# Half of an exact norm moved into an attention whose input norm is folded, a triangular inverse's first level at the loop body's end, and GpSimd's first products between level masks

## The diff under test

The means are taken out of `Wc_down` in the setup, so that the latent attention takes the residual without its norm. The reciprocal deviation multiplies the keys' rows (`k_nat`) and the values on VectorE and the softmax's exponent on ScalarE; the keys go through a transpose. The second half of the exact norm of the coming group (rows 2 and 3 of each four) keeps its quotient in the mixture, one expert later, and its remainder and last steps stand in the second attention. Half of the decay exponential moves from the third attention to behind the last norm. The first level of the inverse (`first_level`) stands at the end of the body (and once ahead of the loop). GpSimd makes the first slice's 22 products between the level masks instead of behind them, two more links ahead of the router's weights, and it waits for the exact norm ahead of the last slice's products.

```diff
 # GpSimd
-            link(pool.tensor_copy(Wkr[:, :, :], Wkv[:, 0:HD].unsqueeze(1).broadcast_to([P, HPC, HD])))
...
+                pool.wait_ge(moved_next, nth(it, 16, 16))
                 for l in range(1, LEVELS):
+                    chain_products(pool, link, src, 0, LEVEL_PRODUCTS[l - 1], LEVEL_PRODUCTS[l])
...
-                pool.wait_ge(moved_next, nth(it, 16, 16))
-                chain_products(pool, link, src, 0)
...
-                chain_links(pool, link, 1, 0, 4)
+                chain_links(pool, link, 1, 0, ROUTER_LINKS)
...
                 pool.wait_ge(S["g_w"], at(it, "g_w", 1))
-                chain_links(pool, link, 1, 4, 16)
+                chain_links(pool, link, 1, ROUTER_LINKS, 16)
                 chain_products(pool, link, src, 2)
                 chain_links(pool, link, 2, 0, 2)
 
+                chain_links(pool, link, 2, 2, 16)
                 pool.wait_ge(x_norm, nth(it, 1, 1, 2))
-                chain_links(pool, link, 2, 2, 16)
-                pool.wait_ge(S["xT_dve"], at(it, "xT_dve", 4))
                 chain_products(pool, link, src, 3)
 # ScalarE
-                            if a_no == 2:
+                            if a_no > 0:
                                 if v == 0:
-                                    act.wait_ge(S["hl_fix"], at(it, "hl_fix", 6 * 4 + 6))
+                                    act.wait_ge(S["hl_fix"], at(it, "hl_fix", 6 * (a_no + 2) + 6))
                                 act.activation(Ssb[:, v % 4], Ssb[:, v % 4], ACT.Exp, scale=rstd[:, v // 4:v // 4 + 1]).then_inc(S["p_exp"], 1)
...
-                half_rstd(3)
                 xT_copy(3)
+                half_rstd(3, 0, 1)
                 act.wait_ge(S["lat_psum"], at(it, "lat_psum", 1))
                 act.activation(latT, bank[2][:, :], ACT.Copy).then_inc(S["lat"], 1)
+                half_rstd(3, 1, 2)
 # TensorE
-                keep_busy(MIX_FILL, 2)
-                to_features(3)
+                residual_features(3, 4, MIX_FILL, 2)
...
-                mm(bank[3][:, :], Wkr[:, :, :].rearrange("p a b -> p (a b)"), latT, start=True, stop=True).then_inc(S["k_psum"], 1)
+                for g in range(G):
+                    ins = mm(bank[7][:, g * 2 * HD:(g + 1) * 2 * HD], latT[:, g * P:(g + 1) * P], Wkv[:, :], start=True, stop=True)
+                ins.then_inc(S["v_psum"], 1)
                 for c in range(C):
                     mm(bank[4 + c][:, :], Wqu[:, c * P:(c + 1) * P], latT, start=True, stop=True).then_inc(S["q_psum"], 1)
+                pe.wait_ge(S["k_rows"], at(it, "k_rows", 1))
                 for g in range(G):
-                    ins = mm(bank[2][:, g * HD:(g + 1) * HD], latT[:, g * P:(g + 1) * P], Wkv[:, HD:2 * HD], start=True, stop=True)
-                ins.then_inc(S["v_psum"], 1)
+                    ins = tr(bank[3][:, g * P:(g + 1) * P], k_nat[:, g].rearrange("p a b -> p (a b)"), ident[:, :])
+                ins.then_inc(S["k_psum"], 1)
                 pe.wait_ge(S["q"], at(it, "q", 4))
-                pe.wait_ge(S["v"], at(it, "v", 4))
                 attention(1, True, 1, Wcp)
 # VectorE
+            def exact_rest(m, part, b):
+                quo, quo_p, quo_e, quo_h, quo_l = quotients[m]
+                q, n, last, op = ((quo_h, 7, quo_p, SUB), (quo_h, 8, quo_e, ADD), (quo_l, 7, quo_e, ADD), (quo_l, 8, quo_e, ADD))[part]
+                step(stt(out=quo_e[:, b, :], in0=q[:, b, :], scalar=row[:, n, 2 * m + b:2 * m + b + 1], in1=last[:, b, :], op0=MUL, op1=op))
...
+            def first_level(it, a):
+
+                for h in range(DH):
+                    dve.wait_ge(S["G_psum"], nth(it, 2, h + 1, a))
+                    dve.wait_ge(S["dec_beta"], nth(it, 2, h + 1, a))
+                    dve.tensor_tensor(MT[:, h, :], bank[4 + h][:, :], decb[:, h, :], ALU.mult).then_inc(S["MT"], 1)
...
+                            if a_no == 1 and u % 2:
+                                exact_rest(1, u // 4, u // 2 % 2)
...
-                            if a_no == 2 and b >= 2:
-                                for part in range(5 * (b - 2), 5 * (b - 1)):
+                            if a_no == 1 and b == 2:
+                                exact_difference(1)
+                            if a_no == 1 and b == 3:
+                                exact_last(1)
+                            if a_no == 2 and b == 3:
+                                for part in range(5):
                                     decay_exponential(part)
...
                     if e == 2:
-                        exact_norm(0)
-                        exact_quotient(1)
+                        exact_difference(0)
+                        exact_last(0)
                     if e == 3:
                         key_rows(it, 1, xn_next)
-                        exact_rest(1)
-                        exact_norm(1)
-
-                layer_norm(3, xres, lambda m: mixture_norm(m) if m else None)
+                        exact_quotient(1)
+
+                mixture_norm(1)
+                half_stats(3, 0, xres)
                 xT_copy(3)
+                half_stats(3, 1, xres)
+                half_root(3, 0)
+                half_root(3, 1)
                 beta_rows(it, 1)
+                wait("v_psum", 3)
+                kv = bank[7][:, 0:G * 2 * HD].rearrange("p (g d) -> p g d", d=2 * HD)
+                dve.tensor_tensor(k_nat, kv[:, :, 0:HD].unsqueeze(2).broadcast_to([P, G, HPC, HD]),
+                                  rstd[:, :].unsqueeze(2).unsqueeze(3).broadcast_to([P, G, HPC, HD]), ALU.mult).then_inc(S["k_rows"], 1)
...
                 xT_copy(5)
+                for part in range(5, 10):
+                    decay_exponential(part)
...
+                first_level(it, 1)
...
-MIX_FILL = 16
+MIX_FILL = 14
+ROUTER_LINKS = 6
+PRODUCTS = 22
+LEVEL_PRODUCTS = (0, 4, 4, 8, 14, 19, 22)
```

More of the change, by code:

```diff
@@ L209, in decoder_kernel @@
         att = cut(12, 2, NH, HD)
+        k_nat = cut(16, G, HPC, HD)
         attT = cut(9, C, N)
@@ L241, in decoder_kernel @@
         sq = cut(21, G, D)
-        quo, quo_p, quo_e, quo_h, quo_l = (unit(u, lo, 2 * D).rearrange("p (b d) -> p b d", d=D) for u, lo in ((21, 0), (21, 512), (22, 0), (22, 512), (1, 512)))
+        quotients = [[unit(u, lo, 2 * D).rearrange("p (b d) -> p b d", d=D) for u, lo in places]
+                     for places in (((21, 0), (21, 512), (22, 0), (22, 512), (1, 512)), ((5, 0), (5, 512), (6, 0), (4, 512), (16, 512)))]
         lan = sb("lan", [P, G, RUN])
@@ L388, in _, with chain_products, product @@
             exchange_decays(NIT + 1)
-        def chain_products(eng, link, src, j):
-            tt = eng.tensor_tensor
+        def chain_products(eng, link, src, j, first=0, last=PRODUCTS):
+            tt, count = eng.tensor_tensor, [0]
+            def product(*operands, known=False):
+                if first <= count[0] < last:
+                    link(tt, *operands, known=known)
+                count[0] += 1
             xs = src[:, :, j * SLICE:(j + 1) * SLICE]
[L395 to L398, removed]
+            product(sl_t[:, :, :], xs, splitter[:, :].unsqueeze(2).broadcast_to([P, G, SLICE]), ALU.mult)
+            product(sl_h, sl_t[:, :, :], xs, ALU.subtract)
+            product(sl_h, sl_t[:, :, :], sl_h, ALU.subtract)
+            product(sl_l, xs, sl_h, ALU.subtract)
             for h in range(DH):
                 w, wh, wl = (d[:, h, j * SLICE:(j + 1) * SLICE].unsqueeze(1).broadcast_to([P, G, SLICE]) for d in (dw[0], dw[1], dw[2]))
-                link(tt, sp_p[:, h], xs, w, ALU.mult)
-                link(tt, sp_e[:, h], sl_h, wh, ALU.mult, known=True)
-                link(tt, sp_e[:, h], sp_e[:, h], sp_p[:, h], ALU.subtract)
+                product(sp_p[:, h], xs, w, ALU.mult)
+                product(sp_e[:, h], sl_h, wh, ALU.mult, known=True)
+                product(sp_e[:, h], sp_e[:, h], sp_p[:, h], ALU.subtract)
                 for a1, b1 in ((sl_h, wl), (sl_l, wh), (sl_l, wl)):
-                    link(tt, sl_t[:, :, :], a1, b1, ALU.mult, known=b1 is wl and a1 is sl_h)
-                    link(tt, sp_e[:, h], sp_e[:, h], sl_t[:, :, :], ALU.add)
+                    product(sl_t[:, :, :], a1, b1, ALU.mult, known=b1 is wl and a1 is sl_h)
+                    product(sp_e[:, h], sp_e[:, h], sl_t[:, :, :], ALU.add)
+            assert count[0] == PRODUCTS, count[0]
         def chain_links(eng, link, j, first, last):
@@ L552, in _, with link @@
             with pool.Fori(0, NIT) as it:
+                linked = [0]
+                def link(operation, *operands, known=False, behind=0):
+                    if linked[0] > behind and not known:
+                        pool.wait_ge(chain_step, nth(it, CHAIN_STEPS, linked[0] - behind))
+                    operation(*operands).then_inc(chain_step, 1)
+                    linked[0] += 1
+                src = xn_next[:, :, :]
+                pool.wait_ge(moved_next, nth(it, 16, 16))
                 for l in range(1, LEVELS):
```

(73 more changed lines are left out.)

7 lines of the change are left out of this document (3 added, 4 removed).

## The computation

```python
x = x + delta_rule(_layernorm(x))             # 2 heads of 128, chunks of 64, a triangular solve each
x = x + cross_attention_tanh(_layernorm(x), ctx)
x = x + mixture_top2_of_4(_layernorm(x))       # hidden 512, layer norms inside and behind it
x = x + latent_attention(_layernorm(x))        # the second attention
x = x + cross_attention(_layernorm(x), ctx)
x = x + mixture_top2_of_8(_layernorm(x))       # hidden 128, gelu

# delta_rule, the decays:
log_decay = -jnp.exp(A_log) * jax.nn.softplus(x @ W_alpha.T + dt_bias)
L_mask = jnp.tril(jnp.exp(jnp.tril(cum[..., :, None] - cum[..., None, :])))
A = solve_triangular(eye - M, eye, lower=True, unit_diagonal=True)

# latent_attention:
latent = x @ Wc_down                           # 256 -> 128
q = (latent @ Wq_up).reshape(Bsz, Tlen, 16, 16)
kv = latent @ Wkv_up                           # one key and one value head of 16 for all 16 heads
k, v = kv[..., :16], kv[..., 16:]
att = softmax(where(causal, q @ k.T / 4, -inf))
y = (att @ v).reshape(Bsz, Tlen, 256) @ Wc_proj
```

## The kernel as it stood

| | |
|---|---|
| time, median of 3 | 5926.64 us (5919.98 to 5928.34) |
| profiled execution | 5926.71 us, its span 5925.0 us |
| TensorE busy | 4872.4 us, 82% |
| VectorE busy | 4148.9 us, 70% |
| ScalarE busy | 2292.7 us, 39% |
| GpSimd busy | 3821.2 us, 64% |
| chain that ended last | TensorE 52%, VectorE 25%, issue 10%, ScalarE 7%, GpSimd 3%, DMA 2% |

### One profiled run, no edit

One profiled execution on the slowest core, in us unless ns is written; L12 is line 12 of the kernel. 1 busy time (PEld: TensorE's weight loads), 2 busy tenths in 40 slices (PEclk: granted clock), 3 DMA queues, 4 the chain that ended last, 5 costly groups with the idle time before them and its releaser, 6 DMA issues.

```text
span 5925.0 us, 105693 instructions
## 1 busy us (share of the span) xinstructions
PE 4872.4 (82%) x28358; PEld 3170.5 (54%) x28358; DVE 4148.9 (70%) x11598; ACT 2292.7 (39%) x4416; POOL 3821.2 (64%) x10626
## 2 busy tenths in 40 slices
PE   1078888988888888888888888888888889888888
PEld 0055655646565565656546565564656556465655
DVE  5857676776767667676766767676676767667686
ACT  0033434444334444433444443444434344443344
POOL 1168485775848577584866848476684857758475
PEclk7589999999999999999999999998999999999999
DMA  3000000000000000000000000000000000000000
GB/s 84 5 12 8 19 1 23 5 8 20 8 20 1 16 12 8 20 5 23 1 12 16 8 20 1 23 5 8 20 8 20 1 23 5 8 20 8 12 1 15
DMA packets 61969, 79.06 MB, mean 13 GB/s; under 512 B 11168, under 2 KB 53808, under 8 KB 61232
## 3 DMA queue, kind: packets, MB, share of 16 engines
q1 hardware_dynamic: 52784, 62.42, 3.2%
q10 hardware_dynamic: 8448, 8.39, 0.4%
HBM read 45.04 MB, written 8.46 MB: 9 GB/s over the span
## 4 chain that ended last, share of the span: by engine, by line
PE 52%; DVE 25%; issue 10%; ACT 7%; POOL 3%; DMA 2%; SPq 1%; DVEq 0%; POOLq 0%; ACTq 0%
PE bank L1058 6%; PE bank L1072 6%; PE bank L1151 5%; PE bank L1082 4%; PE bank L982 3%; PE bank L989 3%; PE bank L1184 3%; PE bank L1104 2%; PE bank L1064 2%; PE bank L1091 2%; POOL arena L560 2%; DVE arena L1877 2%; ACT arena L756 1%; PE bank L1169 1%; ACT arena L743 1%
## 5 line engine op out<-in xcount | busy, mean ns | idle before, releaser
L1742 DVE TENSOR_REDUCE smax<-bank 128x4 f32<-128x512 f32 x768 | 525.2, 684 | 161.1 <-PE bank L1064 121.1
L739 ACT ACTIVATE arena<-bank 128x512 f32<-128x512 f32 x768 | 455.6, 593 | 426.0 <-PE bank L1072 424.4
L1746 DVE TENSOR_TENSOR arena<-bank,smax 128x512 f32<-128x512 f32 x768 | 531.2, 692 | 26.4
L1072 PE MATMUL bank<-ident,arena 128*128 128x128 f32 x3072 | 484.6, 280 | 34.1 <-ACT arena L732 19.4
L1151 PE MATMUL bank<-w,arena 128*128 128x512 f32 x1024 | 499.7, 620 | 14.0 <-DVE arena L1686 14.0
L1058 PE MATMUL bank<-arena 64*128 64x512 f32 x1536 | 452.3, 667 | 64.8 <-DVE arena L1916 27.2
L560 POOL TENSOR_TENSOR arena<-arena,levmask 128x512 f32<-128x512 f32 x192 | 256.8, 1353 | 362.1 <-PE bank L982 237.4
L1082 PE MATMUL bank<-arena 128*32 128x128 f32 x6144 | 327.5, 284 | 190.8 <-ACT arena L743 190.8
L1072 PEld LDWEIGHTS bank<-ident,arena 128*128 128x128 f32 x3072 | 346.3, 141 | 228.6 <-ACT arena L732 90.0
L1184 PE MATMUL bank<-w,arena 128*128 128x256 f32 x2048 | 454.2, 380 | 13.9 <-ACT arena L793 13.9
L494 POOL TENSOR_TENSOR arena<-arena 128x1024 f32<-128x1024 f32 x17 | 32.2, 1896 | 645.9 <-DVE y_nat L1533 645.8
(11 more groups left out here) (427 smaller groups left out, 11906.5 us busy)
## 6 DMA issues: line engine op xcount, KB each, us to landing
arena<-in_x_dram SPq DMA_DIRECT2D x35, 512.0 KB, 3.6
xn_next<-arena SPq DMA_DIRECT2D x17, 512.0 KB, 2.9
arena<-cum_dram SPq DMA_DIRECT2D x17, 512.0 KB, 3.7
arena<-in_ctx_dram SPq DMA_DIRECT2D x16, 512.0 KB, 3.6
out_dram<-arena ACTq DMA_DIRECT2D x16, 512.0 KB, 3.2
xn<-xn_next SPq DMA_DIRECT2D x15, 512.0 KB, 2.9
w<-in_L_ffn_w_dram SPq DMA_DIRECT2D x8, 512.0 KB
w<-in_L_ffn_w_dram SPq DMA_DIRECT2D x1, 1024.0 KB
```

What stands on the lines that cost most here:

```text
L739: act.activation(PT[:, v % 2], bank[3 + v % 2][:, :].rearrange("p (h q) -> p h q", h=QH), ACT.Copy).then_inc(S["pt"], 1)
L1072: ins = tr(bank[3 + v % 2][:, j * P:(j + 1) * P], Ssb[:, v % 4, j, :], ident[:, :])
L1742: dve.tensor_reduce(smax[:, u, :], sc, AX, ALU.max).then_inc(S["s_max"], 1)
L1746: dve.tensor_tensor(Ssb[:, u % 4], sc, smax[:, u, :].unsqueeze(2).broadcast_to([P, QH, P]), ALU.subtract).then_inc(S["s_sub"], 1)
```

## Timing with the edit

Run time went down by 1.8%.

The changed kernel takes 5817.01 us (5814.9 to 5827.62), against 5927.49 us for the kernel before in the same comparison: 0.9818 of it, 95% interval 0.9803 to 0.9832, or about 110 us less. The prediction was 5857 us with a range of 5800 to 5905. In the profiled execution (span 5816.3 us) TensorE is busy for 4795.6 us, VectorE for 4255.7 us, ScalarE for 2318.7 us and GpSimd for 3819.3 us.

The account below looks back on a forecast made before the run. No engine is full; a chain passing between TensorE and VectorE sets the end. Terms -5.8 - 4.7 - 1.5 + 1 + 1 + 5.7 = -4.3 us a body, times 16 about -69 us: 5857 us, range 5800 to 5905.

Parts of the forecast that it names:

- The fold: Ahead of the second attention: transposes follow the mixture's residual directly, latent product starts about 4.5 us earlier; minus 4.5 to 5.
- The exact norm's half out of the mixture: In the mixture's last expert: the second half leaves VectorE, its quotient fits ahead of the accumulation; minus 5.8 us a body.
- The inverse's first level at the body's end: At the loop's turn: the level's VectorE work overlaps the other engines' turn; minus 1.5 us a body.
- The late sum: Third attention, before its last head block: VectorE waits some 5 us for GpSimd's sum, TensorE stands too; plus 5 to 6.5.
- The small costs: Twelve short VectorE steps in the second attention, plus 1 us; half the decay exponential behind the last norm, plus 1 us.
- The strongest other way: Second attention: VectorE steps delay each score-block pair 0.6 us, late sum costs 9 us; about 5945 us; slower had 0.05.

## Looking back

### Why the prediction was right in its time and direction, and what it had wrong

**The main cause.** The kernel is 110 us faster (5817.01 us, from 5927.49) above all because the second attention takes the residual without its norm written out. With that fold alone undone, the changed kernel takes 5922.15 us, 105 us more, which is the kernel before again: of the 7.0 us that a body of the loop loses (it runs 16 times), 6.6 lie between the mixture's end and that attention's first maximum. The fold alone in the kernel before gave only 29 us (5894.99), so it needs something beside it. The first level of the triangular inverse at the loop body's end is part of that: with it alone put back at the start, the changed kernel takes 5899.27 us, 82 us more. No run has these two parts alone. They do not add up, since taking out either one loses 105 or 82 of the 110 us, and since the change also loses 59 us by one wait of GpSimd. Moving half of the exact norm out of the mixture is no part of the gain: with that half put back the kernel takes 5804.01 us. Putting GpSimd's first products back behind the level masks changes nothing either, 5818.76 us. TensorE's mean granted clock is 0.920 in the kernel before and 0.937 in the changed one, 0.922 with the fold undone, 0.924 with the level put back and 0.927 with the fold alone. A higher clock by itself does not make the gain: 54 fillers in place of 16 ahead of the written-out norm gave 0.934, and 5918.58 us.

**The exact norm's half out of the mixture, forecast 5.8 us a body: right as a term, 5.3 us.** The accumulation behind the last expert came that much earlier: VectorE reached it 9.5 us behind the start of TensorE's down products before, and 4.1 us now. But as a move it pays nothing: with the half put back whole the kernel took 5804.01 us, 13 us less than the changed one.

**The fold, forecast 4.5 to 5 us: direction right, size too small, 6.4 us.** The forecast was a latent product (the second attention's first, with `Wc_down`) that starts 4.5 us earlier, and new work behind it that only replaces the old wait for the values. The step that failed is the second: the latent product itself takes 1.97 us instead of 3.77, and the stretch from its start to the attention's first maximum is 2.4 us shorter. The start came 3.9 us earlier on the mean, a little less than forecast. TensorE had stood for 8.9 us and then ran on a granted clock of 0.59; with the transposes of the residual's first half and the fillers inside that gap it is granted 1.00, the 2.4 GHz level, around the product in the changed kernel. With the fold undone the product takes 3.75 us in all 16 bodies, and with it 1.96 us in 15 of 16. The Trainium skill, TensorE: Matmul & The Clock Gate, "What's actually happening", has the same two levels, 1.2 and 2.4 GHz, and the throttled one as the default; the trace agrees with the two durations of the same four products, nearly one to two. The prediction took no gain from the clock there: it counted the product only by its start.

**The inverse's first level at the body's end, forecast 1.5 us: direction right, size too small.** Between the traces before and after it is 1.1 us over the loop's turn (from a body's last expert products to the next one's first level product) and 1.9 us from there to the first attention's first maximum. The first pair of level products takes 2.05 us instead of 3.78, at the full clock. Inside the whole change it is worth more, 82 us: put back, VectorE pauses 4.87 us at the turn ahead of the first matrix, and TensorE waits 4.91 us for it. With the level made before the turn, the pause, 1.5 to 2.7 us, falls on a later copy, and TensorE has only two pauses of its own there, 1.84 and 2.35 us. But TensorE takes 6.8 us over the turn with the level put back and took 4.2 us before, with the level at the same place, so an estimated half of the 82 us (2.6 us a body, times 16) is a pause that grew, and not the level's place.

**The router: a term that was missing.** The changed kernel also lets ScalarE take the mixture router's exponent one transposed block earlier. VectorE had waited 3.35 us for it in the kernel before and waits 0.28 us now; the mixture is 2.7 us shorter a body. With that order alone undone the kernel took 5837.38 us, 20 us more, so about half of it reaches the end.

**The late sum, forecast 5 to 6.5 us given back: right in mechanism, slightly small.** GpSimd's last products wait for the exact norm, which now ends in the second attention. GpSimd's chain of products and additions from there to the sum for the decays was put at 57 us, and the trace has 56.0; VectorE waits 4.54 us for the sum, and the third attention and the stretch from it to the second mixture's gates are 7.2 us longer together. TensorE did come back at a lower clock, as the forecast had it: the attention's last projections take 3.43 us instead of 1.74. With GpSimd's wait moved behind its products, which takes 12.6 us out of that way, the kernel took 5757.84 us, 59 us less than the changed one. The stretch ahead of the gates kept 2.2 us of the 6.6 that it had lost, since a GpSimd operation of 1.9 us then fell beside VectorE's decay steps in 12 of 14 bodies and held one of them.

**The small costs, forecast 1 and 1 us: 1.1 us** for the exact norm's twelve steps in the second attention, and 1.5 us in the stretch that holds the decay steps behind the last norm.

**The strongest other way, a kernel slower than before through the exact norm's steps in the attention,** did not come: it supposed 0.6 us more for every pair of score blocks, and the second attention grew by 1.1 us in all. Its eight steps between the score blocks took 0.47 to 0.56 us each in every body, so they were hardly stretched beside GpSimd. That they fit into VectorE's gaps is argued from the 1.1 us.

**The sum.** The forecast was minus 4.3 us a body, and the traces have minus 7.15. The 2.85 us of difference are the router (2.7), the fold (1.7) and the first level (1.5), less what the late sum and the decay steps cost beyond their terms (2.1), a smaller gain from the half norm (0.5) and small costs elsewhere (0.4). So gains of 5.9 us a body were missed on one side and 3.0 us of smaller gains and larger costs on the other. That the time lay in the range is in part luck: the missed gains alone are 94 us, and would have put it at about 5763 us, below the range.

Left open: why the fold alone loses 5.7 of its 7.7 us elsewhere. 3.4 us of it lie from the last experts' products to the next body's first level product. TensorE stands there for a pause of VectorE (4.7 to 5.3 us, where the kernel before had 2.3 to 2.6 us and then 1.5 to 2.2 us), in which VectorE waits for nothing that the profile shows. That it is the fetch of its instructions is argued only. The Trainium skill, Runtime: NRT & Kernel Launch, "Instruction fetch mechanics", says that a taken branch to a page that is not held forces a fetch before execution goes on; no run here separates this from other causes.

### What to carry to other kernels

Read a matmul's length together with the granted clock of its stretch before using it as a cost: here two places ran at the lower level behind stands of TensorE of 8.9 and 2.6 us. Starting on half of the data, with fillers behind it, repaired the first, while fillers ahead of the written-out norm did not. When work is spread into gaps, follow what waits for its end: a half norm moved behind a whole attention made GpSimd stand for 13 us, and one wait moved behind the work that did not need it was worth 59 us. When a short operation is ten times its usual length in some bodies, look at what the other engines do beside it. In a loop, put what the other engines ask for first ahead of the turn, and undo parts one at a time from the changed kernel as well as adding them to the old one, since 29 us and 105 us were both true of the same part.

### What the runs showed of the hardware

- Pauses that belong to no wait stand at the loop's turn and move with the program: 2.3 to 2.6 us and then 1.5 to 2.2 us on VectorE in the kernel before, 4.7 to 5.3 us in one piece with the fold alone, 4.7 to 5.5 us with the level put back, 1.5 to 2.7 us in the changed kernel.
- VectorE's operations on 128x256 in SBUF took more than twice as long beside GpSimd's of the same size: in the changed kernel the two of the quotient's first step take 1.61 us in the last expert, beside GpSimd's products, and 0.66 us two experts earlier, beside GpSimd's additions on 128x32.
- A short VectorE operation can be held until a long GpSimd one ends. With GpSimd's wait for the exact norm moved behind its last products, a step of 0.17 us on 128x10 took 1.89 us beside a GpSimd operation on 128x1024 of 1.89 us. In the ten traces, each of the 194 VectorE operations that took over 0.9 us more than the median of its line and shape ended within 0.15 us of a GpSimd operation of over 1.2 us.
- 54 fillers in a row held the granted clock at 1.00. It was 0.98 over the 4.4 us behind them, in which TensorE had 1.80 us of work, and 0.55 over the next 3.6 us, though TensorE was busy for 3.56 of them.
